# Node stage written out over its groups, with ScalarE and GpSimd working further ahead

**Profile.** One profiled execution on the slowest core, in us unless ns is written; L12 is line 12 of the kernel. 1 busy time (PEld: TensorE's weight loads), 2 busy tenths in 40 slices (PEclk: granted clock), 3 DMA queues, 4 the chain that ended last, 5 costly groups with the idle time before them and its releaser, 6 DMA issues.

```text
span 2353.8 us, 39575 instructions
## 1 busy us (share of the span) xinstructions
PE 2118.7 (90%) x9840; PEld 1600.4 (68%) x9840; DVE 2148.2 (91%) x7506; ACT 1546.1 (66%) x3065; POOL 1758.2 (75%) x1203
## 2 busy tenths in 40 slices
PE   3766655999999999999999999997999998999997
PEld 3555534777777777777777777775777776777775
DVE  6999985899999999999999999995999998999998
ACT  4777753666666666666666666665777765777764
POOL 3211124788888888888888888886899999999998
PEclk8655567999999999999999999998999999999999
DMA  9999999777777777777777777777898987999885
GB/s 387 416 419 420 418 403 339 128 123 124 123 124 124 124 124 123 124 123 124 123 125 123 125 123 125 123 126 136 269 293 298 302 289 253 297 304 294 294 294 181
DMA packets 141175, 517.19 MB, mean 220 GB/s; under 512 B 20248, under 2 KB 20764, under 8 KB 109968
## 3 DMA queue, kind: packets, MB, share of 16 engines
q0 software_dynamic: 90096, 257.63, 52.3%
q1 hardware_dynamic: 50976, 258.38, 31.9%
HBM read 258.94 MB, written 256.98 MB: 219 GB/s over the span
## 4 chain that ended last, share of the span: by engine, by line
DMA 50%; POOL 39%; issue 9%; DVE 2%; POOLq 1%; PE 0%; ACT 0%; SPq 0%
DMA pre_gates<-pres,rows_u 35%; DMA pre_gates<-pres 15%; POOL pres L487 9%; POOL hs L531 6%; POOL hs L536 5%; POOL g L541 5%; POOL pre_gates L501 4%; POOL M L531 3%; POOL M L536 3%; POOL merge L541 2%; POOL more_results L541 2%; DVE psum L992 1%; POOLq L500 0%; DMA pres<-in_L_gnn_b_x2i 0%; DMA pres<-pre_gates 0%
## 5 line engine op out<-in xcount | busy, mean ns | idle before, releaser
L501 POOL DMA_INDIRECT pre_gates<-pres,rows_u x392 | 618.1, 1577 | 150.1 <-issue 120.1
L487 POOL DMA_INDIRECT pres<-in_x,gather_cols x392 | 387.8, 989 | 119.6 <-DMA pre_gates<-pres,rows_u 98.7
L1115 PE MATMUL psum<-Wh_hi,gT_hi 128*128 128x512 f32 (+1 forms) x782 | 327.9, 419 | 11.7 <-DVE gT_lo L983 7.5
L1115 PE MATMUL psum<-M_hi,gT_hi 128*128 128x512 f32 x784 | 327.5, 418 | 0.1
L1116 PE MATMUL psum<-Wh_lo,gT_hi 128*128 128x512 f32 (+1 forms) x782 | 312.3, 399 | 0.0
L1117 PE MATMUL psum<-Wh_hi,gT_lo 128*128 128x512 f32 (+1 forms) x782 | 312.1, 399 | 0.0
L1117 PE MATMUL psum<-M_hi,gT_lo 128*128 128x512 f32 x784 | 312.0, 398 | 0.0
L1116 PE MATMUL psum<-M_lo,gT_hi 128*128 128x512 f32 x784 | 310.8, 396 | 0.0
L624 ACT COPY pres<-psum 128x512 f32<-128x512 f32 x196 | 115.0, 587 | 286.8 <-DVE in_lo L858 286.8
L1077 PE MATMUL psum<-ident,hs 128*128 128x128 f32 (+1 forms) x782 | 185.8, 417 | 121.1 <-ACT hs L560 120.9
L466 POOL DMA_DIRECT2D pre_gates<-pres x93 | 50.9, 547 | 286.7 <-DMA pre_gates<-pres 286.6
(11 more groups left out here) (178 smaller groups left out, 5589.1 us busy)
## 6 DMA issues: line engine op xcount, KB each, us to landing
pre_gates<-pres POOLq DMA_DIRECT2D x98, 1024.0 KB, 11.7
pres<-pre_gates SPq DMA_DIRECT2D x97, 1024.0 KB, 6.4
xs<-in_x SPq DMA_DIRECT2D x50, 512.0 KB, 8.4
out<-g SPq DMA_DIRECT2D x49, 512.0 KB, 7.1
xs<-in_x SPq DMA_DIRECT2D x24, 1024.0 KB, 9.3
pres<-in_x SPq DMA_DIRECT2D x24, 1024.0 KB, 9.1
Wx<-in_x SPq DMA_DIRECT2D x24, 512.0 KB, 9.8
out<-merge SPq DMA_DIRECT2D x24, 512.0 KB, 8.0
```

What stands on the lines that cost most here:

```text
L487: nc.gpsimd.indirect_dma_start(out=xg[d][t % SLOTS], out_offset=None, in_=x, in_offset=bass.IndirectOffsetOnAxis(ap=gather_cols[:, t, d:d ...
L501: nc.gpsimd.indirect_dma_start(out=pre, out_offset=bass.IndirectOffsetOnAxis(ap=rows_u[:, t % SLOTS, d:d + 1], axis=0), in_=pre_new[d][t % ...
L1115: mm(to, left_hi, right_hi, start=first, stop=False)
```

**Timings so far.**

| what | value |
|---|---|
| time, median of 3 runs | 2354.18 us (2352.68 to 2354.53) |
| the profiled execution's own time | 2355.46 us |
| span of its trace | 2353.8 us |
| busy over the span | PE 90%, DVE 91%, ACT 66%, POOL 75% |
| 1700 to 1760 us | PE 59.26, DVE 60.00, ACT 43.94, POOL 59.31 us busy, DMA share 0.91 |
| 1980 to 1990 us | PE 4.14, DVE 4.42, ACT 2.63, POOL 9.84 us busy |
| 1990 to 2000 us | PE 10.00, DVE 7.78, ACT 6.26, POOL 5.70 us busy |

**Computes.**

```python
h = jnp.maximum(_layernorm(x, axis=-1), 0.0)          # rows of x, rectified
m, v = jnp.mean(h, axis=0), jnp.var(h, axis=0)
h = (h - m) * jax.lax.rsqrt(v + EPS) * gamma + beta   # batch norm: scale a row of A, shift by a row of C
xi = a @ W_x2i + b_x2i                                # a: messages summed over the edges
hh = h @ W_h2h
i_i, i_n = jnp.split(xi, 2, axis=1)
h_i, h_n = jnp.split(hh, 2, axis=1)
input_gate = jax.nn.sigmoid(i_i + h_i)
new_gate = jnp.tanh(i_n + h_n)
out = x + (new_gate + input_gate * (h - new_gate))
```

**Patch.** The two loops over the middle units are written out. ScalarE rectifies the first 12 pairs (all six `h3` buffers) before its first `save_hi3`, where it did 6, and then stays 9 pairs ahead instead of 6. GpSimd scales the group four ahead instead of two, and shifts the one three ahead instead of one.

```diff
         def over_pairs(engine, step):
-            for pos in range(2 * UNIT):
-                step(Pair(0, pos))
-            with engine.Fori(1, UNITS - 1) as i:
+            for unit in range(UNITS):
                 for pos in range(2 * UNIT):
-                    step(Pair(i, pos))
-            for pos in range(2 * UNIT):
-                step(Pair(UNITS - 1, pos))
+                    step(Pair(unit, pos))
...
         def over_groups3(engine, step, more=0):
-            for pos in range(UNIT):
-                step(Group(0, pos))
-            with engine.Fori(1, UNITS - 1) as i:
+            for unit in range(UNITS):
                 for pos in range(UNIT):
-                    step(Group(i, pos))
-            for pos in range(UNIT):
-                step(Group(UNITS - 1, pos))
+                    step(Group(unit, pos))
...
             def nodes3(g3):
-                if g3.shifted(1).there and not in_first(g3.index + 1):
-                    shift_rows(g3.shifted(1))
+                if g3.shifted(3).there:
+                    shift_rows(g3.shifted(3))
                 if g3.shifted(-2).there:
                     finish(g3.shifted(-2))
-                if g3.shifted(2).there:
-                    scale_rows(g3.shifted(2))
+                if g3.shifted(4).there:
+                    scale_rows(g3.shifted(4))
+            assert FIRST_GROUPS == 2
+            scale_rows(Group(0, 2))
+            shift_rows(Group(0, 2))
+            scale_rows(Group(0, 3))
             over_groups3(pool, nodes3, 2)
...
+            RELU_AHEAD = 9
+
+            def in_slots(pair):
+                return isinstance(pair, int) and pair < 2 * len(h3)
+
...
             def pair(p):
                 if p.shifted(1).there:
                     save_hi3(p.shifted(1))
-                if p.shifted(6).there:
-                    relu3(p.shifted(6))
+                if p.shifted(RELU_AHEAD).there and not in_slots(p.shifted(RELU_AHEAD).index):
+                    relu3(p.shifted(RELU_AHEAD))
                 if p.shifted(-1).there:
                     tanh(p.shifted(-1))
-            for k in range(6):
+            for k in range(2 * len(h3)):
                 relu3(FIRST.shifted(k))
             save_hi3(FIRST)
             over_pairs(act, pair)
```

**Predicted.** The prediction took VectorE and GpSimd as full before, and a once-per-group loop through the load of x as the bound after: 2354 + 452 (about 460 less 8 for the pause) gives about 2805 us, 8 in 10 between 2730 and 2880.

**After the run.** Change in run time: +21.1%.

The changed kernel took 2848.8 us (median of 4 runs, 2845.94 to 2849.35), the kernel before, beside it, 2353.43 us (4 runs, 2350.13 to 2354.53): a ratio of 1.2109, 95% interval 1.2094 to 1.2123, or 495.4 us more. The profiled execution took 2845.94 us by itself, its span is 2844.2 us.

What follows compares the result with a forecast made beforehand.

Steps and rivals of the forecast that it cites:

- The slack before: Before, ScalarE reached the relu of x four adds behind; the load landing 9.6 us after issue left 2.5 us.
- three pair steps: ScalarE's relu of x moves from pair step 22 to 19, to 1.5 us after the load's issue.
- The in-order wait: On ScalarE the relu waits in order for the load of x, and the tanh behind it waits too.
- 12.2 us a group: Loop through the load of x, once per group: 12.2 us instead of 7.04, for 90 groups about 460 us more.
- the landing of x: Load of x from issue to landing, 7.3 us of the loop; with the busy queue's 9.6 us about 3010 us total.
- the other pieces: Rest of the loop per group: 0.87 us to the issue, relu 1.10, tanh 1.01, mix_a 0.68, add 1.23.
- the queue would have run empty: The load of x lands in 7.3 us because its DMA queue has run empty.
- The pause of the loop: VectorE's 7.8 us idle between 1980 and 2000 us, where the loop comes round, is removed: 8 us less.
- The 2344 us: If loads of x land before ScalarE asks, the pause and some small VectorE gaps are saved: about 2344 us.

**Why the prediction was right, and where a term was too small.**

**The main cause.** Because ScalarE stays nine pairs ahead, it comes to the relu of a group's x right behind the issue of that load by the sync engine (in one turn at 2003.32 us, after 2002.65). ScalarE runs its list in order, so the tanh behind that relu is late, VectorE stops at the first mix (mix_a), ahead of the add that releases the next load, and the latency is paid once per group. VectorE waited 90 times for this tanh, 497.5 us together, and the kernel became 495.4 us slower. With the nine pairs alone put into the kernel before, it took 2853.1 us; with the whole change and only the load of x put ahead of the sync engine's wait for the add, 2351.2 us.

**The slack before.** The busy shares before do not show it. There the relu came four adds after the one that released the load, with a slack that the forecast reckoned at 2.5 us. The trace before bears out how small it was: ScalarE waited for x 12 times, 0.9 us at the longest (us in total, times, longest):

```profile
ACT hs L560 <- DMA xs<-in_x: 3.2, 6, 0.9
ACT M L560 <- DMA Wx<-in_x: 0.9, 1, 0.9
ACT hs L560 <- DMA edge_rows<-in_x: 0.6, 1, 0.6
ACT hs L560 <- DMA Wx<-in_x: 0.6, 3, 0.3
ACT hs L560 <- DMA Wh<-in_x: 0.5, 1, 0.5
```

The forecast moved the relu three pair steps (10.6 us) forward against that slack; this step held.

**The in-order wait.** The forecast needed the tanh to stand behind a relu that waits for a DMA, though its own operand was ready. In one turn of the trace after, the operand was there at 2005.30 us and the tanh began at 2011.30. The Trainium skill, "Perfetto Trace Analysis", section "Tensor Engine Instruction (MATMUL, LD_WEIGHTS)", says of VectorE, ScalarE and GpSimd that they are strict FIFO, unlike TensorE's queue; this trace agrees for ScalarE, by those 6.00 us.

**The size.** Forecast were 12.2 us a group and 2805 us; measured 12.67 us and 2848.8 us. The mis-sized term is the landing of x, taken as 7.3 us from the one load at the beginning of the stage before; it took 7.8 us at the median after. One turn, from a gate load at 2001.80 us to the next at 2014.20, takes 12.40 us, and its chain of waits gives 7.63 us of that to the load; the other pieces, 4.77 us, were forecast as 4.89. If they take as long in every turn, the mean of 12.67 us leaves about 7.9 us for the load; the relu's wait agrees, 7.24 us in the mean of 90 and 6.98 in this turn. The 0.47 us by which a group took longer than forecast make 42 of the 44 us that were missing. The forecast took the shorter landing because the queue would have run empty, and that held: in this turn the DMA share was 0.00 from 2010.30 to 2014.20 us.

The landing of 7.8 us is that of a load issued behind a gate load of 1 MB and a store of 0.5 MB. With the whole change and ScalarE only seven pairs ahead, x took 5.0 to 5.4 us: there the sync engine waits for GpSimd's finish and issues the store 3.4 us and x 3.8 us after the gate load (1904.66 and 1905.05 after 1901.26). That the gate load in front makes the difference is not shown by a run of its own. The Trainium skill, "DMA: Bandwidth & Descriptors", section "Anatomy of one DMA — SWDGE (gpsimd) path", gives about 2.0 us fixed and the bytes at 436 GB/s for one DMA, measured on GpSimd's issue path and not on the sync engine's. By it the 2 MB of all three, taken as one DMA, are an estimated 6.8 us, and 0.5 MB alone an estimated 3.2 us. In the trace the three together took 8.5 us from the first issue to the landing of x (2001.80 to 2010.28), so this case is slower than that, and the measured numbers decide.

**The pause of the loop.** The forecast took 8 us off for VectorE's pause of 7.8 us where the program's loop came round, as written-out code has none. For the changed kernel the sum may leave the pause out, but not for that reason: with the nine pairs alone put into the kernel before, which keeps the program's loop, no such pause shows either, as all 89 intervals between two loads of x lie between 12.1 and 14.0 us. The reading that fits is that the wait for x covers it. In the two kernels that have the written-out code and not the loop through x, at most 2 us of the gain show: 2351.2 us with x loaded ahead of the wait for the add and 2354.6 us seven pairs ahead, beside 2353.2. The trace with x loaded first has no such pause, but VectorE's idle time there is spread over short waits: between 1660 and 2340 us it adds up to about 9 us by stretches of 20 us, as it adds up to about 10 us, the pause of 7.8 included, in the kernel before. The 2344 us that the forecast named in case the loads land in time therefore promised too much: that step, 8 us and more from the pause and the small gaps, did not hold in these two kernels. Why VectorE's idle time came back as short waits, and whether the written-out code alone would keep the 8 us, was not tried.

**What to carry to other kernels.**

How far an engine may run ahead is set by the event that releases the load of its operand, and not by the number of buffers alone: with the same buffers, nine, eight and seven pairs ahead took 2848.8, 2443.9 and 2354.6 us. Here that event was a wait for an add that does not use x at all, ahead of the load in the sync engine's list. Count the steps from the release of the load to its use, and compare them with the landing time under load. If the use comes to stand within one landing time of its release, and a later instruction of the same in-order list is needed for the next release, the latency closes a loop and is paid on every turn. In the trace of this kernel VectorE, GpSimd and the DMA engines were busy little more than half of the time, and one wait for a load occurred exactly once per turn; moving the issue of the load ahead of the unrelated wait undid it.

**What the runs showed that was not expected.**

The same 512 KB load of x took 7.8 us to land with the DMA engines at a mean share of 0.52 (nine pairs ahead) and 7.7 to 7.8 us at 0.78 (eight pairs ahead), both times right behind a gate load and a store. Where it was issued apart from the gate load, it took 4.9 to 5.4 us at 0.83 to 0.84 (nine pairs ahead with x loaded first, and seven pairs ahead). In the kernel before, right behind both again, it took 7.7 to 8.9 us at 0.88 between 1800 and 2200 us, and 8.3 to 10.1 at 0.90 between 1690 and 1900. The landing went with what was issued just ahead of the load more than with the mean share, which in the kernel after is a mean of bursts and of stretches at 0.00.
